# Two per-image 128x128 products with residuals: the stores are issued by GpSimd instead of ScalarE

### Which function is being tuned?

```python
def _L0_cond_ref(x, subjects, weights):        # x 64x128x2048
    return jnp.einsum('bct,bcd->bdt', x, weights[subjects])    # weights 32x128x128
def _L1_cond_ref(x, condition, weights):
    return jnp.einsum('bct,bcd->bdt', x, weights[condition])   # weights 16x128x128
x = x + _L0_cond_ref(x, itok_B_0_30, L0_cond_weights)
x = x + _L1_cond_ref(x, itok_B_0_15, L1_cond_weights)
```

### What does the change do?

ScalarE keeps only the load of the indices. GpSimd's loop over groups is written out in 16 turns. Turn g first waits for the last addition of group g-2, issues that group's store, and then loads the indices and makes the four picks for group g. Behind the turns come the pick for the product that nothing reads, the store of group 14, the four stores of the last group's images, and the waits for all stores to land. SyncE, VectorE and TensorE keep their programs.

```diff
--- before.py
+++ after.py
@@ -101,13 +101,20 @@
                 nc.gpsimd.tensor_copy(aT[:, k, :], w0T_sb[:, bass.ds(subject, 1), :]
                                       .rearrange("c a d -> c (a d)")).then_inc(picked, 1)
 
+            def store(g):
+                pool.wait_ge(half1_added, (g + 1) * GROUP + 4)
+                pool.dma_start(out[g, :, :], slots_of(g % GROUPS)).then_inc(x_out[g % GROUPS], 16)
+
             pool.wait_ge(idx_in, 16)
             pool.wait_ge(w1_ident, 1)
             pool.wait_ge(w0_ident, 1)
 
 
-            with pool.Fori(1, BATCH + 1, GROUP) as row:
-                of = load_indices(row, GROUP, "turn")
+            for g in range(NGROUPS):
+                if g >= 2:
+                    store(g - 2)
+                row = g * GROUP + 1
+                of = load_indices(row, GROUP, f"group{g}_")
                 for k in range(0, GROUP, 2):
                     pool.wait_ge(m_done, row + k)
                     pick(of[k], k)
@@ -115,6 +122,15 @@
             of = load_indices(BATCH + 1, 1, "behind")
             pool.wait_ge(m_done, BATCH + 1)
             pick(of[0], 0)
+            store(NGROUPS - 2)
+            for n in range(GROUP):
+                b = BATCH - GROUP + n
+                pool.wait_ge(half1_added, b + 5)
+                pool.dma_start(out[NGROUPS - 1, :, n * T:(n + 1) * T],
+                               xs[:, b % SLOTS, :]).then_inc(x_out_last, 16)
+            for s in range(GROUPS):
+                pool.wait_ge(x_out[s], 16 * len(range(s, NGROUPS - 1, GROUPS)))
+            pool.wait_ge(x_out_last, 16 * GROUP)
 
         def tensor_program(pe):
             def load_conditions(row, n, name):
@@ -204,19 +220,6 @@
         def scalar_program(act):
             act.dma_start(idx_sb[:, :, :].rearrange("a n r -> a (n r)"),
                           idx.rearrange("n r -> (n r)").rearrange("(a n) -> a n", a=1)).then_inc(idx_in, 16)
-
-            for g in range(NGROUPS - 1):
-                s = g % GROUPS
-                act.wait_ge(half1_added, (g + 1) * GROUP + 4)
-                act.dma_start(out[g, :, :], slots_of(s)).then_inc(x_out[s], 16)
-            for n in range(GROUP):
-                b = BATCH - GROUP + n
-                act.wait_ge(half1_added, b + 5)
-                act.dma_start(out[NGROUPS - 1, :, n * T:(n + 1) * T],
-                              xs[:, b % SLOTS, :]).then_inc(x_out_last, 16)
-            for s in range(GROUPS):
-                act.wait_ge(x_out[s], 16 * len(range(s, NGROUPS - 1, GROUPS)))
-            act.wait_ge(x_out_last, 16 * GROUP)
 
         sync_program(nc.sync)
         scalar_program(nc.scalar)
```

### Where does the old version spend its time?

How to read it: one execution, slowest core, us unless ns; L and a number is a source line. 1 busy time by engine, 2 the same in 40 slices (tenths; PEclk the granted TensorE clock), 3 DMA queues, 4 the chain that set the end, 5 groups by cost and what they waited for, 6 DMA issues and landing times.

```text
span 323.4 us, 2002 instructions
## 1 busy us (share of the span) xinstructions
PE 258.2 (80%) x642; PEld 117.9 (36%) x643; DVE 176.4 (55%) x195; POOL 18.0 (6%) x72
## 2 busy tenths in 40 slices
PE   0069999999894997969599696967969798596980
PEld 0034443444341443424244243423424243242430
DVE  2506776766573572747437364662736657174570
POOL 0010000100000000000000000000000000000000
PEclk9999999999999897999979799997989999799897
DMA  7999999999999999999999999999999999999997
GB/s 306 472 389 454 454 385 393 448 454 394 446 450 413 434 450 418 430 450 422 426 450 430 418 450 430 418 450 434 413 450 442 405 450 446 405 446 450 413 409 300
DMA packets 5332, 137.39 MB, mean 425 GB/s; under 512 B 593, under 2 KB 594, under 8 KB 594
## 3 DMA queue, kind: packets, MB, share of 16 engines
q1 hardware_dynamic: 2592, 70.26, 50.8%
q10 hardware_dynamic: 2738, 67.11, 48.2%
HBM read 70.26 MB, written 67.11 MB: 425 GB/s over the span
## 4 chain that ended last, share of the span: by engine, by line
DMA 61%; PE 34%; DVE 2%; issue 0%; SPq 0%
PE ps_x L141 32%; DMA xs<-x 31%; DMA out<-xs 30%; PE ps_ab L127 2%; DVE xs L183 2%; SPq L80 0%; SPq L78 0%
## 5 line engine op out<-in xcount | busy, mean ns | idle before, releaser
L141 PE MATMUL ps_x<-xs,m 128*128 128x512 f32 x512 | 247.8, 629 | 33.8 <-DMA xs<-x 33.8
L183 DVE TENSOR_TENSOR xs<-ps_x,xs 128x1024 f32<-128x1024 f32 x128 | 156.8, 1225 | 127.7 <-PE ps_x L141 127.7
L141 PEld LDWEIGHTS ps_x<-xs,m 128*128 128x128 f32 x512 | 98.2, 202 | 138.4 <-issue 90.2
L127 PE MATMUL ps_ab<-w_sb,aT 128*128 x130 | 27.2, 291 | 21.9 <-POOL aT L101 17.0
L127 PEld LDWEIGHTS ps_ab<-w_sb,aT 128*128 128x128 f32 x130 | 23.8, 193 | 56.5 <-issue 56.5
L101 POOL COPY aT<-w0T_sb 128x128 f32 x65 | 17.3, 296 | 283.4 <-DVE m L177 268.4
L177 DVE TENSOR_TENSOR m<-ps_ab,ident 128x128 f32<-128x128 f32 x65 | 18.3, 281 | 2.9 <-PE ps_ab L127 2.9
L172 DVE TENSOR_TENSOR w0T_sb<-ident,w0T_sb 128x4096 f32<-128x4096 f32 x1 | 4.4, 4426 | 2.5 <-DMA w0T_sb<-w 2.5
L172 DVE TENSOR_TENSOR w_sb<-ident,w_sb 128x2048 f32<-128x2048 f32 x1 | 2.3, 2292 | 5.7 <-DMA w_sb<-w 5.7
L92 POOL TENSOR_SCALAR_AFFINE_SELECT ident<-ident 128x128 f32<-128x128 f32 x1 | 0.3, 295 | 0.2 <-POOL ident L90 0.2
L90 POOL MEMSET ident<- 128x128 f32 x1 | 0.2, 205 | 0.3 <-POOLq L242 0.3
## 6 DMA issues: line engine op xcount, KB each, us to landing
xs<-x SPq DMA_DIRECT2D x16, 4096.0 KB, 27.2
out<-xs ACTq DMA_DIRECT2D x15, 4096.0 KB, 32.5
out<-xs ACTq DMA_DIRECT2D x4, 1024.0 KB, 9.9
w0T_sb<-w SPq DMA_DIRECT2D x1, 2048.0 KB, 9.3
w_sb<-w SPq DMA_DIRECT2D x1, 1024.0 KB, 4.8
idx_sb<-idx ACTq DMA_DIRECT2D x1, 0.7 KB
```

The costliest lines, as they stand in the source:

```text
L127: return nc.tensor.matmul(ps_ab[:, k % 2, 0:C], aT[:, k % GROUP, :], w1_sb[:, bass.ds(condition, 1), :].rearrange("c a d -> c (a d)"), sta ...
L141: last = nc.tensor.matmul(ps_x[:, h, n * BANK:(n + 1) * BANK], m[:, s % 2, :], xs[:, s, col:col + BANK], start=True, stop=True)
L183: return nc.vector.tensor_tensor(xh, ps_x[:, h, :], xh, ALU.add)
```

### What were the times without the change?

| | |
|---|---|
| Time, median of 3 | 324.58 us |
| Profiled execution, its own time | 324.76 us |
| Its span, granted TensorE clock | 323.4 us, 0.951 |
| TensorE matmul busy | 258.2 us (80%) |
| VectorE busy | 176.4 us (55%) |
| GpSimd busy | 18.0 us (6%) |
| Moved by DMA | 137.39 MB, mean 425 GB/s |
| Load queue, stores' queue, kind | both hardware_dynamic |
| A group's load, issue to landing | 27.2 us median |
| A group's store, issue to landing | 32.5 us median |
| A last image's store, issue to landing | 9.9 us median |

### What happened to the run time?

Slower: a run takes 0.68% more time than it did.

The changed kernel takes 326.76 us (median of 4 runs, 326.47 to 327.79) against 324.61 us (median of 4, 324.49 to 324.75): the ratio is 1.0068, with a 95% interval from 1.0051 to 1.0085. The profiled execution took 326.83 us, its span is 325.0 us.

A forecast was written before the change was run, and what follows sets the result against it. The prediction took the DMA engines to bound the kernel throughout (323.3 us, unchanged by the move), and added 0.6 us to the 324.58 us before for a later last store and slower queue: 325.2 us, between 323.2 and 328.5 us.

The forecast's parts named there:

- range and sign: Whole kernel: 323.2 to 328.5 us; slower by over 0.2% with chance 0.42, within 0.2% 0.34, faster 0.24.
- the DMA engines bound the kernel: Whole span: DMA engines busy in all slices but first and last; 137.39 MB at 425 GB/s is 323.3 us.
- the new queue moves stores at the same rate: 67.11 MB of stores change queue at no cost; a 1% rate loss on half the bytes would be 1.6 us.
- a slightly later issue is hidden in the steady state: Steady state: a store issued a microsecond or two later lands when it did before, as loads keep the engines busy.
- 19.5 us per group: Steady state: four groups go round together, each slot through a 34.20 us store, 27.16 us load, about 16 us compute.
- GpSimd has room: GpSimd's picks: 0.53 us a pair after 6.77 us idle, needed 11 us later; store issues delay no matrix product.
- other stores ahead of the last one hide a slow issue in the tail: Tail, after the last store's issue by 315.6 us: about 5 us of other stores hide most of a slower issue.
- some 5 us of other stores in the tail: Tail: span ends 7.8 us after the last store's issue, though 1 MB takes 2.5 us; other stores fill about 5 us.
- 0.6 us would be lost to a later last store and a slower queue: End of kernel and store queue: 0.6 us added to 324.58 us, the queue's rate being the least known term.
- the new queue might share the engines so that loads run ahead: Last slice, 8.1 us at 300 GB/s: a filled tail at 425 GB/s would take off 2.4 us, to 322.2 us.

### Why the prediction held in range and sign, and what it missed

The main cause is the order of GpSimd's statements at the end; the queue by itself cost 0.1%. The store of group 14 stood behind the pick for the product that nothing reads, which waits for work on the last group. It was issued at 303.37 us instead of 295.82 us, and the DMA engines, which bound the kernel, were 19% busy between 300 and 304 us. With that store moved ahead of the pick, and every store still on GpSimd's queue, the kernel took 325.07 us, 1.0010 times the time before (1.0000 to 1.0020), against 1.0068 (1.0051 to 1.0085) for the change as made.

- **That the DMA engines bound the kernel, and that the new queue moves stores at the same rate: right.** Between 60 and 290 us both traces show 433 GB/s, and the stores took 48.1% of the engines' time against 48.2%. In the Trainium skill, "DMA: Bandwidth & Descriptors", section "Issuing engines are not separate DMA queues", DMAs of all issuing engines run on the same 16 DMA engines and interleave. The trace agrees: loads on SyncE's queue and stores on GpSimd's took 50.6% and 48.1% of the time of the same 16 engines.
- **That a slightly later issue is hidden in the steady state: right.** The first product of the last group started at 297.61 us, against 297.57 us before. The prediction set 19.5 us per group; its own terms, 34.20 + 27.16 + 16 us for four groups, give 19.3 us, and nothing hangs on the difference.
- **That GpSimd has room, since it idles for 6.8 us before a pair of picks, which is needed 11 us later: half of the question.** It asked whether stores delay picks, and they don't: TensorE's wait for picks was 16.8 us, all in the start, against 17.0 us. It never asked whether a pick's wait delays a store, and so put that term at nothing. In the turns a store is due just ahead of the next pick, so nothing is held. Behind them the order is the other way round: the data of group 14 was ready at 294.19 us, and the last pick held its store until 303.37 us. This is the step that failed.
- **That other stores ahead of the last one hide a slow issue in the tail: true only while there are such stores.** It looked at the last store alone. The late store of group 14 left the engines with nothing to move: 3.2 us were lost, and the idle time that the kernel before had at its very end gave back 1.8 us. The same store held back on ScalarE's hardware queue until the last pick might start left a gap of 2.5 us in the trace, and the median was 325.29 us against 324.81 us before. Held for one image more it left 4.0 us and a median of 327.48 us against 324.75 us. The prediction also read some 5 us of other stores in the tail. The kernel before moved 294 GB/s between 315.6 and 323.4 us, 2.3 MB, of which 1.05 MB are the last store's own, so about 3 us of others lay ahead, and the engines were nearly idle at the end.
- **That 0.6 us would be lost to a later last store and a slower queue: near in size, by luck, and not for these reasons.** With the store of group 14 in its place 0.3 us remain (0.0 to 0.6 us by the interval). The rate didn't fall, and in this kernel the last store was issued at 315.90 us, against 315.2 us before, while the span was 323.2 us against 323.4 us. What remains lies outside the span: time less span is 1.8 us in the profiled execution, against 1.4 us for the kernel before.
- **That the new queue might share the engines so that loads run ahead, for 322.2 us: it did not happen.** The last load landed at the same time, within 0.04 us.

So the forecast of 325.2 us, a loss of 0.6 us, was 1.6 us short. It left out the store's place. Writing out the turns cost nothing that can be measured: alone it gave 0.9994 times the time before (0.9983 to 1.0005).

What stays open is how often the late store is hidden, and whether it costs more on the software queue. With the store held back on ScalarE the kernel took 1.0015 times as long (1.0004 to 1.0026) in the median, less than the change as made, with 1.0068, and 1.0045 (1.0025 to 1.0065) when it was timed again on another chip. In us that is 0.5 against 2.15 and 1.8. Two differences between the kernels are known: 0.4 us outside the span with the software queue, and a hold and an issue that are together 0.7 us longer on GpSimd, where the pick itself comes first. Added to the 0.5 us they make 1.6 us at most, an estimate that no run tests. So it is shown that the late store is needed for most of the loss, and that a store held long enough costs time on the hardware queue too; that the queue plays no part in the size isn't shown. The gap was 1.9 and 3.2 us in two traces of one and the same kernel, with first products of 3.70 and 5.40 us. One execution of the changed kernel took 325.09 us and lost nothing in its span, but no trace was taken of one that hid the late store.

### What carries over to other kernels?

When transfers move to an engine that also computes, read its program in order, and for each transfer name the latest wait that now stands ahead of it, above all behind the loop, where the regular spacing ends. In a kernel bound by DMA, as this one, an issue may be late for as long as other transfers are queued; find where that backlog runs out (here at the last load) and put every transfer that is ready by then ahead of any wait for what comes after. Work whose result nobody reads, as the last pick here, still carries its wait.

### What did the runs show of the hardware?

The time less the span grew by about 0.4 us with the stores on the software queue: 326.83 - 325.0 = 1.8 us and 324.98 - 323.2 = 1.8 us, against 324.76 - 323.4 = 1.4 us. It did so in every execution: 1.78 to 1.87 us in the 22 with all stores on that queue, with the late store or without it, and 1.36 to 1.50 us in all others. With only the first store on that queue it was 1.5 us, as without any. Which of the other stores brings it was not tried.

An issue occupied GpSimd for 531 ns and ScalarE's queue for 338 ns in the median, and the row of the issue tells nothing of the landing, whose median for a group was 31.6 us after the issue. The Trainium skill, "Perfetto Trace Analysis", section "DMA Instruction — SWDGE (GPSIMD)", says that such an instruction's end in the profile is the end of its descriptor generation and not of the data; this row agrees, 0.53 us beside 31.6 us.
